# GCN rounds 4 to 6: bias by a bf16 matmul into PSUM, one ScalarE scaling, own rows added by the gather

**Trace summary.** The page is one execution under the profiler, slowest core; times in us unless marked ns, Lnnn a source line. Parts: engine busy times, 40 slices in busy tenths (PEclk is TensorE's granted clock), DMA queues, the critical chain, the costliest instruction groups (busy, mean ns, idle before and its releaser), DMA issues.

```text
span 4050.5 us, 78069 instructions
## 1 busy us (share of the span) xinstructions
PE 2824.0 (70%) x16100; PEld 2209.1 (55%) x16100; DVE 3139.4 (78%) x10303; ACT 2199.5 (54%) x5721; POOL 2210.9 (55%) x2216
## 2 busy tenths in 40 slices
PE   4997888888888888322488888888765423366665
PEld 4996666656665665222266665666555322244443
DVE  6888888859996998677688986888655588677665
ACT  0005777767776777211289987988744555311111
POOL 1006777745553554555445543554477565477776
PEclk9558999999999999555599998999867655587777
DMA  4434767776666665999845554555455565433332
GB/s 89 92 81 124 191 190 189 193 172 154 150 147 124 147 149 140 164 174 167 167 138 160 164 157 126 162 161 154 137 153 151 143 159 151 126 99 96 98 98 78
DMA packets 784256, 578.65 MB, mean 143 GB/s; under 512 B 85579, under 2 KB 698795, under 8 KB 784090
## 3 DMA queue, kind: packets, MB, share of 16 engines
q1 hardware_dynamic: 713770, 435.25, 38.5%
q0 software_dynamic: 70400, 142.50, 19.1%
HBM read 335.72 MB, written 243.51 MB: 143 GB/s over the span
## 4 chain that ended last, share of the span: by engine, by line
DVE 25%; POOL 21%; issue 19%; ACT 14%; PE 12%; DMA 4%; SPq 3%; DVEq 1%; ACTq 1%; POOLq 0%
POOL g_src L552 12%; POOL g_dst L552 5%; POOL out_dram L606 4%; DVE run L1434 4%; ACT x_out L929 3%; ACT e_out L929 3%; DMA loc<-table 3%; DVE z_st L1383 3%; SPq L279 2%; DVE u_st L1383 2%; DVE v_sb L1478 2%; ACT e L929 2%; DVE v_sb L1475 2%; PE ps_e L662 2%; PE ps_h L662 2%
## 5 line engine op out<-in xcount | busy, mean ns | idle before, releaser
L552 POOL DMA_INDIRECT g_src<-table,index_slot_or_local x1000 | 998.0, 998 | 798.3 <-PE ps_e L628 393.4
L552 POOL DMA_INDIRECT g_src<-table,index_slot_or_zero x600 | 592.8, 988 | 552.8 <-PE ps_e L628 312.1
L929 ACT ACTIVATE x_out<-v_sb,u_nb,u_rs 125x128 f32<-125x128 f32 x1000 | 411.7, 495 | 0.0
L552 POOL DMA_INDIRECT g_src<-in_x_dram,index_src x200 | 214.1, 1070 | 351.7 <-PE ps_xT L628 263.3
L1434 DVE TENSOR_TENSOR_SCAN run<-mask,run,ps_e 128x500 f32<-128x500 f32 (+1 forms) x275 | 343.9, 1251 | 80.0 <-PE ps_e L628 47.8
L633 PE MATMUL ps_r<-ident,run 128*125 128x128 f32 x600 | 126.3, 343 | 388.8 <-DVE run L1434 386.8
L633 PEld LDWEIGHTS ps_r<-ident,run 128*125 128x125 f32 x600 | 96.5, 229 | 451.6 <-DVE run L1434 338.9
L761 PE MATMUL ps_h<-x2T,w_gcn 128*128 128x500 f32 x500 | 265.1, 612 | 63.4 <-ACT x2T L929 47.6
L628 PE MATMUL ps_e<-ident,g_src 125*128 125x125 f32 x1300 | 230.5, 307 | 109.8 <-DMA g_src<-table,index_slot_or_local 96.5
L639 PEld LDWEIGHTS ps_h<-w_gcn,h2T 128*125 128x125 f32 x2000 | 256.3, 193 | 70.5 <-issue 67.1
L628 PEld LDWEIGHTS ps_e<-ident,g_src 125*128 125x128 f32 x1300 | 174.1, 161 | 192.1 <-issue 107.0
(11 more groups left out here) (256 smaller groups left out, 7649.7 us busy)
## 6 DMA issues: line engine op xcount, KB each, us to landing
table<-e_out SPq DMA_DIRECT2D x400, 224.0 KB
g_dst<-table SPq DMA_DIRECT2D x300, 224.0 KB
x_in<-in_x_dram SPq DMA_DIRECT2D x200, 224.0 KB
out_dram<-x_out SPq DMA_DIRECT2D x200, 224.0 KB
table<-loc SPq DMA_DIRECT2D x150, 224.0 KB
loc<-table SPq DMA_DIRECT2D x150, 224.0 KB
g_src<-table,index_slot_or_local POOLq DMA_INDIRECT x1000
work<-in_dst_ext_dram SPq DMA_DIRECT2D x50, 250.5 KB
```

The lines of the kernel that those rows point to most:

```text
L552: pool.indirect_dma_start(out=dst[:, j, :], out_offset=None, in_=src, in_offset=bass.IndirectOffsetOnAxis(ap=index[:, j:j + 1], axis=0)).t ...
L929: return nc.scalar.activation(out_, in_, func, bias=bias, scale=scale)
```

**Timings so far.**

| what | value |
|---|---|
| time, median of 3 runs (lowest to highest) | 4049.46 us (4042.97 to 4060.78) |
| profiled execution: time, span | 4052.31 us, 4050.5 us |
| mean granted TensorE clock, share of full speed | 0.823 |
| busy: PE, DVE, ACT, POOL | 2824.0, 3139.4, 2199.5, 2210.9 us |
| chain that ended last: DVE, POOL, issue, ACT, PE | 25%, 21%, 19%, 14%, 12% |

**Task.**

```
deg = segment_sum(ones, dst with self loops); dinv = rsqrt(deg); norm = dinv[src] * dinv[dst]

def gcn_layer(h, W, b):
    return segment_sum((h @ W)[src] * norm[:, None], dst) + b
h = relu(gcn_layer(x, W1, b1))
h = relu(gcn_layer(h, W2, b2))
h = gcn_layer(h, W3, b3)
h = 0.8 * segment_sum(h[src] * norm[:, None], dst) + 0.2 * h
x = layernorm(x + leaky_relu(h))
```

**Change tried.** In rounds 4 to 6 the own rows are loaded by a direct DMA into the buffer that the gather will write (the tiles g_src and g_dst take turns by pair), and the gather's indirect DMA adds the source rows to them. The second transpose and VectorE's add go away. The weight matmuls leave their PSUM group open, and one more matmul adds sqrt(deg) times the bias to it: sqrt(deg) and the bias are each split into three bf16 parts and laid out as a 76-row product. ScalarE then scales once by 1/deg, with the relu, into the row buffer; VectorE's bias add and the second scaling go away. In rounds 4 and 5 the scale is zero on rows that are not the last of their destination. The parts of sqrt(deg) and of the bias are made once, after rounds 0 and 1, with a trip of sqrt(deg) through HBM. Some tiles share space with buffers used early.

```diff
@@ -100,27 +102,38 @@
...
 
         mask = sb("mask", [128, E], U8)
...
@@ -141,7 +158,15 @@
         mb = sb("mb", [2 * HID, 2])
         centre = sb("centre", [128, 1])
         centre_i = sb("centre_i", [128, 1], I32)
-        length = sb("length", [BLOCKS * NB, WIDE])
+        length_all = sb("length", [128, WIDE])
+        length = length_all[0:BLOCKS * NB, :]
+        b_left = length_all[:, 0:3 * D].rearrange("p (i d) -> p i d", i=3)
+        root_rest = length_all[0:TK, 384:384 + 2 * P].rearrange("p (h c) -> p h c", h=2)
+        halves = length_all[:, 640:WIDE].bitcast(BF16)
+        root_split = halves[0:TK, 0:6 * P].rearrange("p (a h c) -> p a h c", a=3, h=2)
+        b_split = halves[:, 768:768 + 9 * D].rearrange("p (i c d) -> p i c d", i=3, c=3)
+        b_diag = [halves[0:BIAS_K, 1920 + i * J * D:1920 + (i + 1) * J * D].rearrange("p (j d) -> p j d", j=J)
+                  for i in range(3)]
         emb = sb("emb", [BLOCKS * NB, WIDE])
         eps_col = sb("eps_col", [128, 3])
 
...
@@ -191,7 +215,8 @@
...
-        found = sb("found", [P, J, P])
+        found = early_part(P, J * P).rearrange("p (j c) -> p j c", j=J)
+        assert early_at[0] == EARLY
...
@@ -290,8 +314,12 @@
         class Parts:
 
 
-            def __init__(self, r, k, like=None):
+            def __init__(self, r, k, like=None, step=0):
                 self.r, self.k, self.like = r, k, like
+
+                self.odd = (k if like is None else like) % 2
+                done = ((PAIRS + 1) // 2, PAIRS // 2)[self.odd]
+                self.fills = step + ((k if like is None else like) // 2 + 1 + (r - 4) * done)
                 at = CHAIN.get(r)
                 self.K = None if at is None else at * PAIRS + k
...
@@ -426,7 +454,7 @@
                 for b in range(2):
                     prep_load(k, b)
 
-            selfs = {3: (0, 1, 2), 4: (3,), 5: (4,), 6: (5,), 7: (6, 3)}
+            selfs = {3: (0, 1, 2), 7: (6, 3)}
...
@@ -435,14 +463,16 @@
 
                         wait(sp, "x_T", 2 * part.K + b - 2, sep=True)
                         transfer(sp, x_in[b][:, :, :], node_rows(a["x"], 2 * (part.K - PAIRS) + b), got_x[b])
+                    if r in (4, 5, 6):
+                        if not (isinstance(k, int) and k < 2):
+                            wait(sp, "e_T", 2 * r * PAIRS + g - 4, sep=True)
+                        transfer(sp, sum_all[part.odd][b], edge_rows(table[r - 1], g), got_fill[part.odd][b])
                     if r in selfs:
                         if r == 3:
                             if not isinstance(k, int) or k:
                                 wait(sp, "e_var", 2 * PAIRS + g - 2, sep=True)
                         elif r == 7:
                             wait(sp, "e_w", 2 * g - 3, sep=True)
-                        elif r != 4 or not isinstance(k, int) or k:
-                            wait(sp, "e_self_T", 2 * (r - 4) * PAIRS + g - 2, sep=True)
                         for i, t in enumerate(selfs[r]):
                             transfer(sp, self_in[i][b][:, :, :], edge_rows(table[t], g), got_self[b])
...
@@ -484,6 +514,20 @@
                 by = 2
                 loads(r, 0, Parts(r, 0))
                 weight_stores(r - 1)
+                if r == 1:
+                    sp.wait_ge(s["root_cut"], 5)
+                    for a_ in range(3):
+                        sp.dma_start(root_dram[a_].rearrange("(h t p) -> t h p", h=2, p=P),
+                                     root_split[:, a_, :, :]).then_inc(s["root_put"], 16)
+                if r == 2:
+                    sp.wait_ge(s["root_put"], 48)
+                    sp.wait_ge(s["lane_set"], 12)
+                    for c in range(3):
+                        for a_ in range(3):
+                            lo = 32 * c + J * a_
+                            sp.dma_start(root_rows[lo:lo + J, :, :],
+                                         root_dram[a_].rearrange("(g j p) -> j g p", j=J, p=P)
+                                         ).then_inc(s["root_in"], 16)
                 for k in range(1, peeled + 1):
                     loads(r, k, Parts(r, k))
...
@@ -534,24 +578,26 @@
...
-            def gather(dst, src, index, sm):
+            def gather(dst, src, index, sm, op=ALU.bypass):
                 for j in range(J):
                     pool.indirect_dma_start(
                         out=dst[:, j, :], out_offset=None, in_=src,
-                        in_offset=bass.IndirectOffsetOnAxis(ap=index[:, j:j + 1], axis=0)
+                        in_offset=bass.IndirectOffsetOnAxis(ap=index[:, j:j + 1], axis=0), compute_op=op
                     ).then_inc(sm, 16)
...
@@ -569,6 +615,10 @@
                         gather(g_src_all[b], a["x"], column(index, g), got_src[b])
                         wait(pool, "e_T", G + b - 2)
                         gather(g_dst_all[b], a["x"], column("dst", g), got_dst[b])
+                    elif r in (4, 5, 6):
+
+                        pool.wait_ge(got_fill[q][b], LOAD * Parts(r, k).fills)
+                        gather(sum_all[q][b], table[r - 1], column(index, g), got_sum[q][b], ALU.add)
                     else:
                         wait(pool, "e_T", G + b - 2)
                         gather(g_src_all[b], table[r - 1], column(index, g), got_src[b])
...
@@ -689,14 +739,16 @@
                         if r in (3, 6):
                             wait(pe, "z_sb", last_first[r])
                     if r in (4, 5, 6):
-                        wait(pe, "e_scaled", 2 * (K - 4 * PAIRS) + b - before)
+                        wait(pe, "e_rdy", G - before)
                     else:
                         wait(pe, "scan", G - before)
-                    wait_dma(pe, got_src[b], K + 1, 16 * J)
-                    to_cols(e_bank(r, b), lambda j: g_src[b][:, j, :]).then_inc(s["e_T"], 1)
+                    buf = g_src
                     if r in (4, 5, 6):
-                        wait_dma(pe, got_self[b], 3 * PAIRS + (r - 4) * PAIRS + k + 1, LOAD)
-                        to_cols(r_bank(r, b), lambda j: self_in[0][b][:, j, :]).then_inc(s["e_self_T"], 1)
+                        buf = (g_src, g_dst)[part.odd]
+                        wait_dma(pe, got_sum[part.odd][b], part.fills, 16 * J)
+                    else:
+                        wait_dma(pe, got_src[b], (K if r < 4 else K - 3 * PAIRS) + 1, 16 * J)
+                    to_cols(e_bank(r, b), lambda j: buf[b][:, j, :]).then_inc(s["e_T"], 1)
 
                 def edge_out(b):
 
@@ -707,8 +759,17 @@
                         wait(pe, "scan", G)
                         by_rows("e", run[b], w_sage_neigh[:, :]).then_inc(s["e_rows"], 1)
                     elif r in (4, 5, 6):
-                        wait(pe, "self_add", 2 * (K - 4 * PAIRS) + b)
-                        by_rows(e_bank(r, b), run_self[b], w_gcn[r - 4][:, :]).then_inc(s["e_rows"], 1)
+                        if r == 4 and isinstance(k, int) and k == 0:
+                            pe.wait_ge(s["root_in"], 9 * 16)
+                            pe.wait_ge(s["diag"], 10)
+                        wait(pe, "scan", G)
+                        bank = e_bank(r, b)
+                        for j in range(J):
+                            mm(rows(bank)[:, j, :], run[b][:, j * P:(j + 1) * P], w_gcn[r - 4][:, :],
+                               start=j == 0, stop=False, skip_group_check=True)
+                        mm(ps[bank][0:P, 0:J * D], root_rows[:, bass.ds(g, 1), :].rearrange("k o p -> k (o p)"),
+                           b_diag[r - 4][:, :, :].rearrange("k j d -> k (j d)"), start=False, stop=True,
+                           skip_group_check=True).then_inc(s["e_rows"], 1)
                     else:
                         if r in (1, 2):
                             wait(pe, "e_rdy", G - 1)
@@ -841,6 +902,13 @@
                 if r < 2:
                     wait(pe, "loc1_sb", min(m, 2 * PAIRS - 1))
                     wait(pe, "loc2_sb", min(m, 2 * PAIRS - 1))
+                if r == 0:
+
+                    pe.wait_ge(s["setup_act"], 2)
+                    for h in range(2):
+                        i = nc.tensor.transpose(ps["h3"][0:TK, h * P:(h + 1) * P],
+                                                col["root"][:, h * TK:(h + 1) * TK], ident[0:P, 0:P])
+                    i.then_inc(s["root_T"], 1)
                 pe.wait_ge(s["emb_rdy"], 1)
                 n, stop = AFTER[r].start, AFTER[r].stop
                 for i in range(n, stop + 2):
...
@@ -963,12 +1033,6 @@
                     wait(act, "e_var", nth)
                     f(e_sd[b][:, :], e_mv[b][:, :, 1] if r == 0 else e_v[b][:, :], ACT.Sqrt,
                       bias=eps_col[0:P, 0:1]).then_inc(s["e_std"], 1)
-                if r in (4, 5, 6):
-                    wait_dma(act, put_e[b], K, LOAD)
-                    wait(act, "e_biased", 2 * (K - 4 * PAIRS) + b, sep=True)
-                    by_col(e_out[b], e2[b], "dv2", g, ACT.Relu if r < 6 else ACT.Copy
```

(145 more changed lines are left out.)

**Outcome.** New time over old: 1.0454, so slower.

| kernel | time, us (median) | ratio to before, 95% interval |
|---|---|---|
| before (same chip) | 4052.36 | |
| changed | 4236.5 (4230.4 to 4251.5) | 1.0454 (1.0425 to 1.0484) |

The change made the kernel 184 us slower. Of the 178 us between the two profiled executions, 175 lie in rounds 4 to 6. A round is taken here from its first gather to the first gather of the next one, as the timeline of GpSimd shows them; round 5 ran from 2446 to 2881 us before and from 2482 to 2957 us after.

The account below looks back on a forecast made before the run. It took engines and a chain of waits to bound rounds 4 and 5, and GpSimd's gathers round 6. Sum: 4049 - 95 + 35 + 12 + 5 = 4006 us, range 3945 to 4070.

Parts of the forecast that it names:

- Where the limits were before: Rounds 4 and 5: engines and a 16.3 us chain of waits limit; round 6: GpSimd's gathers, about 10 us a pair.
- What rounds 4 and 5 gain, 95 us: Rounds 4 and 5: less engine work gives 14.4 us a pair, 1.9 us less, over 50 pairs: minus 95 us.
- The load behind the stores costs round 6 some 35 us, and rounds 4 and 5 nothing: Round 6: gathers wait for own rows loaded behind stores, 11.5 us a pair instead of 10, plus 35 us.
- The gather costs the same when it adds: Round 6: gathers taken at 0.97 us each plus 0.3 us between them, with no extra for the add.
- rival: Rounds 4 to 6: adding gather 1.8 us instead of 1.27 with gap, about 4090 us; any slower ending had 0.17.
- First loads of the rounds, 12 us: Start of rounds 4 to 6: first load stands ahead of the first gather, three times 4 us, plus 12 us.
- setup, 5 us: Setup: making the split parts of sqrt(deg) and the bias costs some 5 us.

**Why the prediction was wrong.**

The kernel came out at 4236.5 us, where 4006 us were forecast. The main cause has two parts that act in different rounds. In round 6 the gather that adds holds GpSimd for 1.54 us where a plain one holds it for 0.94 us, and GpSimd sets the pace there: the round went from 287 to 387 us, and with the adding gathers alone, no load of own rows ahead of them, it still took 382 us. In rounds 4 and 5 the load of own rows stands behind stores in SyncE's queue and closes a loop, which the dearer gathers lengthen further: the two rounds went from 869 to 944 us, and fell to 787 us when the load was issued ahead of the stores, with everything else kept.

- **Where the limits were before.** The prediction put them at the engines in rounds 4 and 5, and at GpSimd in round 6. Right: pairs followed each other every 16.2 to 16.3 us in rounds 4 and 5 and every 10.0 us in round 6.
- **What rounds 4 and 5 gain, 95 us.** Right in size as the engines' share, and never collected: the two rounds took 75 us more. With neither the load nor the add (a plain gather, the own rows left out of the sum) they took 772 us in place of 869, which is 97 us less, at 14.1 us a pair where 14.4 were forecast. The step that failed is the silent one that GpSimd and SyncE, with time to spare before, would keep up. With the load behind the stores a turn of gathers, transposes, node work, stores, load and landing takes 35.7 us for two pairs. With the load issued early the adding gathers, at 15.0 us a pair, come out just behind the engines' 14.1.
- **The load behind the stores costs round 6 some 35 us, and rounds 4 and 5 nothing.** This step failed in rounds 4 and 5. With the late load and a plain gather, round 6 took 321.5 us, the forecast 35 us more than before, but partly by luck: a pair took 12.3 us where 11.5 were forecast, and the round's start and end were shorter. Behind adding gathers the load cost round 6 only 5 us (387 against 382 us). But rounds 4 and 5 paid for the same wait: with a plain gather the late load cost 63 us there (835 against 772 us), and with the adding gather 162 us (944 against 782 us). The order of stores and loads was read for the round without node work only. In rounds 4 and 5 SyncE first waits for ScalarE to finish x_out, the output of the chain over the nodes, then issues the stores and only then the load; its waits for x_out there came to 127 us in round 5.
- **The gather costs the same when it adds.** This is the step that failed in round 6, where a gather was taken at 0.97 us and 0.30 us between: it measured 1.54 us with the same gap, 14.76 us a pair. The prediction named a rival, an adding gather of 1.8 us with its gap that holds rounds 4 to 6 and ends at 4090 us in all, and it hit that price (1.84 us). With the load left out the change ended at 4066.8 us, and with the load issued early at 4086.3 us, gathers setting the pace in all three rounds; as made, it ended 150 us above that, by the queue, which the rival did not have.
- **First loads of the rounds, 12 us, and setup, 5 us.** The 12 us, for which no row was given, were right in size: from SyncE's issue of the last store of the table that a round reads to the first gather of rounds 4, 5 and 6, 3.1, 2.8 and 2.8 us passed before and 7.5, 7.3 and 5.8 us after, 12 us more in all. The 5 us of setup cannot be told from the runs: the stretch ahead of round 4 is 2013.7 us against 2012.5, and it ranged from 2006 to 2035 us over all the kernels tried.
- **The bias half.** With it alone, and the own rows loaded, transposed and added as before, the kernel took 18 us less, 0.9969 of before. It is the half that the change could keep.

The Trainium skill, page "DMA: Bandwidth & Descriptors", section "Rules for kernel authors", says that an accumulating DMA reads its destination and writes it later, so that it must wait for the semaphore of an earlier DMA on the same bytes. That is why the gather has to wait for the load; no run here left that wait out while the load stayed. The same section of the Trainium skill advises to issue a DMA early and to wait for it late. The traces agree: moved ahead of the stores, the load's wait on GpSimd in round 5 fell from 101 to 18 us.

What stays open: with the load moved the kernel is still 30 us above before. Rounds 4 to 6 make 12 us of that (1167.2 against 1155.3 us); the stretch ahead of round 4 makes 14 us (2026.6 us), and it ranged from 2006 to 2035 us over all these kernels, which differ little there. That part was not traced further.

**What to carry to other kernels.**

When work moves from an engine into a DMA, the DMA's issuer has to be priced anew: time the form of transfer that will be used, not its plain sibling, and see in which stage the issuer already sets the pace. When a load becomes something that another transfer waits for, follow it through its in-order queue and look at what it stands behind; a prefetch that was harmless with an engine's work ahead of its use closes a loop when it feeds the first step of the pipeline. Two such costs can be worth more together than their sum, as in rounds 4 and 5 (171 us for both, 63 for the late load and 10 for the add alone), or less, as in round 6 (112 us for both, 46 and 106 alone), so test each alone and both.

**What the hardware showed that was not expected.**

An indirect DMA that adds held GpSimd 1.54 us for 128 rows of 512 bytes, against 0.94 us for the one that writes. It made 144 packets where the plain one made 32 (70400 for 2200 plain ones before; 137600 less 1600 x 32, over 600), but no slower landing: the last transposes of round 6 began 1.9 us after the end of the last adding gather (from 3330.83 + 1.54 to 3334.31 us), and 2.3 us after the plain one before (from 3151.93 + 0.94 to 3155.18 us).

TensorE's mean granted clock in round 5 fell from 0.97 to 0.89 of full speed (2.4 GHz) in the changed kernel, where TensorE stood waiting for gathers in each turn, and was 0.97 with the load issued early. In one such turn TensorE had waited 6.4 us for gathered rows; from 2610.4 to 2613.2 us it was granted 0.50 (1.2 GHz), and from 2616.0 to 2623.1 us 1.00. Four transposes took 1.09 us in the first stretch and 0.43 us in the second, two matmuls of 500 columns 1.67 and 0.84 us, both on the chain that ended last. So about 1.5 us of the turn's 35.7 us is the lower clock, which follows from the loop.

In four of the kernels (without the load, without the add behind the late or the early load, and without both), the radial network after round 6 ran at the lower level (1.2 GHz: granted 0.50 in 3169 to 3196 us with the add alone left out, against 0.93 in the like stretch of the changed kernel, 3342 to 3365 us), its matmuls of 500 columns at 1.87 us for two instead of 1.00 us. Just before, TensorE had waited 2.5 us for ScalarE in both. This makes their round 7 some 12 us longer (363.3 against 351.5 us). That is part of their totals and not of the rounds compared above. No run shows why these four and not the others.
